# Token attention of an eight-stage transformer kernel: keys laid out block-diagonally in the moving operand of tiled score products in plain float32, all transfers of the keys issued by SyncE

## The chip, the cores and the metric

The kernel runs on one core of a Trainium2 chip. A core has five engines with instruction queues of their own: TensorE (PE; its weight loads are shown as PEld), VectorE (DVE), ScalarE (ACT), GpSimd (POOL) and SyncE (SP), which computes nothing and issues DMA transfers. ACT can issue transfers too. The engines meet through semaphores alone. The metric is the device time of one execution in microseconds, lower is better.

## The reference, cut to what matters

Eight images of 256 tokens with 256 channels pass through eight stages; the one before the last, `L1_attn_b` (stage B1 of the kernel), attends inside each token: its 32 half-heads of depth 8 attend to each other.

```python
q = _split_qk(x @ Wq.T, b, n) * SCALE      # b, n, 32 half-heads, depth 8
k = _split_qk(x @ Wk.T, b, n)
v = (x @ Wv.T).reshape(b, n, H, 2 * D).transpose(0, 2, 1, 3)
att = jnp.nan_to_num(jnp.einsum('bnqd,bnkd->bnqk', q, k))
att = jax.nn.softmax(att.astype(jnp.float32), axis=-1)
diff = att[:, :, :H, :H] - lam * att[:, :, H:, H:]
out = jnp.einsum('bnah,bhnd->bnad', diff, v)
out = out * jax.lax.rsqrt(jnp.mean(out * out, axis=-1, keepdims=True) + EPS) * (1.0 - LAM_INIT)
return out.reshape(b, n, DIM) @ Wo.T + bo
```

So each token has a 32 x 32 score matrix over a depth of 8, and an image has 256 of them.

## The kernel before, in words

The stages that matter are F5 (a feed-forward stage), B1 (the token attention) and F7 (the last feed-forward stage). Every engine runs one list of steps: `together` counts slots, and each stage has a function `at_slot(g)` that emits the steps due at a slot; `due(g, offset)` gives the image whose step with that offset falls there. An image has eight slots (`ROUNDS`), so a step with offset 9 of one image stands beside the step with offset 1 of the next. F5 and B1 overlap by a few slots, and B1 and F7 too. Engines execute strictly in that order, and each step first waits for semaphores (`wait(name, image, count)`). In what follows T is the end of an image's second score half on PE, and b an image.

**PE, per image in steady state.** The output product of image b-3 (`y_out`), the two halves of `turned` for b-1 (transposes the normalised probabilities), `x_turned` for b+2 (transposes its normalised input, so it waits for `xn` from DVE), `scores(b, 0)`, the two halves of `attend` for b-1, `scores(b, 1)`, `a_turned` for b-2, and the query, key and value products of b+2. A score half is 32 products, each over 96 rows: four tokens stand block-diagonally in the stationary operand `b1_Q`, and the 96 rows hold the three terms of a float32 product split in two float32r parts (high times high, low times high, high times low). A product gives 128 x 32 scores. `attend` is already tiled: each half is 16 products of 128 columns in plain float32, four column groups of 32 side by side (`tile_position=(0, 32 * i)`).

**DVE, per image:** `less_maximum(b, 0)` (clamp, row maximum, subtraction, three passes over 128 x 1024), `weights_of(b, 0)` (sum, reciprocal, factor, weighting), `less_maximum(b, 1)`, the low parts of a^T, Q and K, `weights_of(b, 1)`, the statistics of b+3, `square_sums(b-1)`, and `normalise(b+3)`. **ACT** copies results out of PSUM (with the high parts of Q and K), takes the exponentials (`probs`), and squares. **POOL:** `clipped(b-1)` (line 795, waits for the attention output that came back by DMA), `row_bias(b+2)` (line 765), `rstd_of(b+3)` (lines 750 and 752), then `token_heads(b-1)`, which ends in the step `hn`.

**Transfers, per image.** Q, K, V and the attention output change layout through DRAM. SP stores the split Q and K (`store`, four transfers each) and V, then issues, in this order: `load_out(b-1)` (four transfers, line 624), eight of the twelve of `load_q(b+1)` (line 604, each to 8 partitions), and `load_v(b)` (eight transfers, line 616). ACT issues the other four of `load_q` (line 1106) and both of `load_k` (lines 1119 and 1121). `b1_Q` is one buffer, cleared once by POOL, so `load_q(b+1)` waits for both score halves of b:

```python
def load_q(b):
    if b == 0:
        sp.wait_ge(stack_clear, 1)
    wait("scores", b - 1, TT)
    wait("qstore", b, 64)
```

The keys have two buffers.

Of the kernel before, what the change touches and what calls it, by code (L numbers as in the profile page):

```python
# [49 lines left out]
HALVES, DEPTH1 = 32, 8  # L50
GROUP = 4
# [33 lines left out]
def increments(st):  # L85
# [36 lines left out]
    if st.kind == "tokens":  # L122
        n.update(qp=1, kp=1, vp=1, qh=1, ql=1, kh=1, kl=1, vev=1, qstore=64, kstore=64, qload=16 * 3 * GROUP, kload=32)
# [27 lines left out]
def build(nc, T, out):  # L151
    ctx = ExitStack()
    with ctx:
# [35 lines left out]
        with nc.sbuf_tensor("b1_Q", [P, HALVES * GROUP * GROUPS], F32R) as b1_Q:  # L189
# [45 lines left out]
        xT = (sb("xT_h", [P, CT, S], F32R), sb("xT_l", [P, CT, S], F32R))  # L235
        QT = (sb("QT_h", [P, CT, S], F32R), sb("QT_l", [P, CT, S], F32R))
        KT = (sb("KT_h", [P, CT, S], F32R), sb("KT_l", [P, CT, S], F32R))
        V = sb("V", [P, TT, 16, 32])
        with nc.sbuf_tensor("b1_K2", [P, 2048], F32R) as b1_K2, nc.sbuf_tensor("b1_O", [P, GROUPS * 16], F32) as b1_O, \
                nc.sbuf_tensor("b1_V", [P, TT, C], F32) as b1_V, nc.sbuf_tensor("b1_DT", [P, BLOCKS, 64], F32) as b1_DT:  # L240
            pass
        Qs = sb("Qs", [P, 8 * 2 * S], F32R)
        Ks = sb("Ks", [P, 8, S], F32R)
# [10 lines left out]
        b1_P = V[:].rearrange("p a h d -> p (a h d)").rearrange("p (g b) -> p g b", g=GROUPS)  # L254
        tok_max, weight_sum = sb("m1", [P, HALVES]), sb("r1", [P, TT, HALVES])
        half_scale, half_sum = sb("half_scale", [P, 1]), sb("half_sum", [P, 64])
# [7 lines left out]
        b1_K = [Ks[:].rearrange("p g t -> p (g t)"), b1_K2[:]]  # L264
# [25 lines left out]
        q_groups = nc.dram_tensor("q_groups", [2, 2, GROUP, C, GROUPS], F32, kind="Internal").ap()  # L290
        o_groups = nc.dram_tensor("o_groups", [2, P, GROUPS * 16], F32, kind="Internal").ap()
        v_tokens = nc.dram_tensor("v_tokens", [2, S, C], F32, kind="Internal").ap()
        k_groups = nc.dram_tensor("k_groups", [2, 2, GROUP, C, GROUPS], F32, kind="Internal").ap()
# [177 lines left out]
        def _(sp):  # L471
# [25 lines left out]
            for s, st in enumerate(STAGES):  # L497
# [86 lines left out]
                if st.kind == "tokens":  # L584
                    def tokens(s):
                        wait = waits_of(sp, s)
                        def store(b, low, stored, loaded, n_loaded, parts, dram):
                            wait(low, b, 1)
                            wait(loaded, b - 2, n_loaded)
                            for term in range(2):  # L590
                                for c in range(CT):
                                    sp.dma_start(dram[b % 2, term, :, c * P:(c + 1) * P].rearrange("i p g -> p i g"),
                                                 parts[term][:, c, :].rearrange("p (i g) -> p i g", i=GROUP).bitcast(F32)).then_inc(sig.sem[stored], 16)

                        def load_q(b):
                            if b == 0:
                                sp.wait_ge(stack_clear, 1)
                            wait("scores", b - 1, TT)
                            wait("qstore", b, 64)
                            blocks = b1_Q[:].rearrange("p (h i n) -> p h i n", h=2, i=GROUP)  # L600
                            for t3, term in enumerate((0, 1, 0)):
                                for i in (0, 1, 2) if t3 < 2 else (0, 1):
                                    r = 32 * t3 + DEPTH1 * i
                                    sp.dma_start(blocks[r:r + DEPTH1, :, i, :].bitcast(F32),
                                                 q_groups[b % 2, term, i].rearrange("(d h a) g -> d h (a g)", d=DEPTH1, h=2)).then_inc(sig.sem["qload"], 16)
# [21 lines left out]
                        def at_slot(g):  # L627
                            for b in due(g, 9):
# [5 lines left out]
                            for b in due(g, -13):  # L634
                                store(b, "ql", "qstore", "qload", 16 * 3 * GROUP, QT, q_groups)
                            for b in due(g, -12):
                                store(b, "kl", "kstore", "kload", 32, KT, k_groups)
# [1800 lines left out]
```

## Time and profile before

| what | value |
|---|---|
| median of 3 runs | 1203.97 us (1200.27 to 1204.58) |
| profiled execution, first to last instruction | 1204.3 us (no other time of that execution is given) |
| first score product of B1 / end of the last | 799.74 us / 1034.79 us |
| first up product of F7 | 1044.35 us |

Times in the profile count from the first instruction. The chain of waits is the work that ended last, followed back; its rows give start, duration, engine, what is written, and the line. In the timeline a row gives start, duration, engine, line, operation, output<-input, shapes and count. "PEclk" is the granted clock of TensorE as a share of full speed: 1.00 is 2.4 GHz and 0.50 is 1.2 GHz. A plain float32 product leaves two MATMUL records, so `x64` of `attend` are its 32 products.

### The profile page before, as it was taken

What the parts mean: (1) busy time and instruction counts of PE and PEld (TensorE: products, weight loads), DVE (VectorE), ACT (ScalarE), POOL (GpSimd) and SP (SyncE); (2) the same over time, 40 slices, a digit from 0 to 9 for tenths busy, and PEclk for the clock granted to TensorE, in tenths of its full rate; (3) what the DMA queues carried; (4) which work ended last, traced back from release to release, by engine and by line L of the source; (5) the groups of instructions that cost most, each with busy time, mean ns of one, the idle gap of its engine ahead of it and who ended that gap; (6) DMA issues with size and microseconds to landing.
All of it is one profiled execution on the core that took longest, in us unless ns stands there. A gap on an engine that the chain in (4) does not pass through costs nothing.

```text
span 1204.3 us, 21333 instructions
## 1 busy us (share of the span) xinstructions
PE 1006.6 (84%) x8146; PEld 883.3 (73%) x8146; DVE 714.8 (59%) x1323; ACT 367.6 (31%) x663; POOL 319.5 (27%) x352
## 2 busy tenths in 40 slices
PE   3589988665779787788879999998888887799998
PEld 3466755445667665656658999998888887799998
DVE  4458775534667777876664554545566654644443
ACT  2136554422322222242333322321222221232222
POOL 4102220027754573221110031100333332330000
PEclk9569998886889989987768999976677775599999
DMA  8735340000120002554410000335666665210000
GB/s 231 213 117 169 125 117 24 2 1 18 28 79 1 1 1 65 172 175 124 134 33 1 2 1 1 74 78 105 122 132 131 132 132 88 36 36 10 19 18 19
DMA packets 147429, 89.38 MB, mean 74 GB/s; under 512 B 109632, under 2 KB 136256, under 8 KB 146560
## 3 DMA queue, kind: packets, MB, share of 16 engines
q1 hardware_dynamic: 142960, 70.45, 24.0%
q10 hardware_dynamic: 2944, 12.59, 3.6%
q0 software_dynamic: 1424, 4.98, 1.4%
q8 instruction: 65, 1.06, 0.4%
q14 instruction: 36, 0.29, 0.1%
HBM read 54.16 MB, written 33.55 MB: 73 GB/s over the span
## 4 chain that ended last, share of the span: by engine, by line
PE 63%; DVE 19%; issue 6%; ACT 4%; SPq 3%; DMA 2%; POOL 2%; DVEq 0%; ACTq 0%; POOLq 0%
PE SC L373 16%; PE SC L2145 9%; PE pb L373 8%; PE OT L373 7%; PE pa L373 4%; PE OT L1893 3%; DVE mx L1319 3%; PE SC L1846 2%; PE SC L1875 2%; PE OT L2172 2%; PE OT L2070 2%; PE pa L2340 2%; DMA b_Q<-q_groups 1%; DVE OS L1487 1%; DVE ON L1676 1%
## 5 line engine op out<-in xcount | busy, mean ns | idle before, releaser
L373 PE MATMUL SC<-xT_h,w_h 128*128 128x256 f32 x512 | 148.6, 290 | 10.0 <-DVE xT_l L1736 7.8
L373 PE MATMUL SC<-xT_l,w_h 128*128 128x256 f32 x512 | 146.9, 287 | 0.0
L373 PE MATMUL SC<-xT_h,w_l 128*128 128x256 f32 x512 | 146.1, 285 | 0.0
L373 PEld LDWEIGHTS SC<-xT_h,w_h 128*128 128x128 f32 x512 | 98.9, 193 | 13.4 <-DVE xT_l L1736 11.5
L1319 DVE TENSOR_REDUCE mx<-SC 128x4 f32<-128x1024 f32 x64 | 78.1, 1221 | 48.3 <-PE SC L1846 47.9
L373 PE MATMUL OT<-w,Qs 128*128 128x256 f32 x768 | 104.3, 285 | 2.2 <-DVE Qs L1746 1.4
L373 PEld LDWEIGHTS SC<-xT_h,w_l 128*128 128x128 f32 x512 | 99.1, 194 | 0.0
L373 PEld LDWEIGHTS SC<-xT_l,w_h 128*128 128x128 f32 x512 | 98.6, 193 | 0.0
L373 PEld LDWEIGHTS OT<-w,Qs 128*128 128x128 f32 x768 | 96.4, 191 | 2.8 <-DVE Qs L1746 1.6
L1742 DVE TENSOR_TENSOR hidden_f<-SC,silu_gate 128x512 f32<-128x512 f32 x64 | 44.1, 689 | 76.7 <-ACT silu_gate L1199 76.7
L1746 DVE TENSOR_TENSOR Qs<-hidden_f,Qs 128x512 fp32r<-128x512 f32 x64 | 44.7, 698 | 44.7 <-ACT Qs L1207 44.7
L1199 ACT ACTIVATE silu_gate<-SC 128x512 f32<-128x512 f32 x64 | 38.2, 597 | 100.2 <-PE SC L373 99.7
L2340 PE MATMUL pa<-ident,xn 128*128 128x128 f32 x192 | 35.0, 312 | 40.3 <-DVE xn L1295 21.1
L750 POOL TENSOR_SCALAR ve<-mv 128x2 f32<-128x2 f32 x32 | 7.2, 225 | 206.7 <-DVE mv L1272 117.1
L1568 DVE TENSOR_SCALAR pr<-SC 128x1024 f32<-128x1024 f32 x16 | 19.6, 1225 | 69.9 <-PE SC L2145 69.9
L2145 PE MATMUL SC<-b_K,b_Q 96*128 96x32 f32 x256 | 56.9, 375 | 4.3 <-DMA b_Q<-q_groups 4.3
L2145 PEld LDWEIGHTS SC<-b_K,b_Q 96*128 96x128 f32 x256 | 56.1, 310 | 5.9 <-DMA b_Q<-q_groups 4.7
L2145 PE MATMUL SC<-Ks,b_Q 96*128 96x32 f32 x256 | 56.7, 375 | 2.3 <-DMA b_Q<-q_groups 2.3
L2145 PEld LDWEIGHTS SC<-Ks,b_Q 96*128 96x128 f32 x256 | 56.1, 310 | 3.3 <-DMA b_Q<-q_groups 2.4
L2340 PEld LDWEIGHTS pa<-ident,xn 128*128 128x128 f32 x192 | 24.5, 157 | 45.8 <-issue 26.0
L1207 ACT ACTIVATE Qs<-hidden_f 128x512 fp32r<-128x512 f32 x64 | 40.4, 632 | 50.6 <-DVE hidden_f L1742 49.8
L946 ACT ACTIVATE a_pr<-SC 128x1024 f32<-128x1024 f32 x32 | 32.8, 1026 | 44.0 <-PE SC L1875 44.0
(413 smaller groups left out, 2693.7 us busy)
## 6 DMA issues: line engine op xcount, KB each, us to landing
Qs<-q_stack SPq DMA_DIRECT2D x56, 128.0 KB, 2.9
k_stack<-KT_h SPq DMA_DIRECT2D x16, 256.0 KB, 2.4
k_stack<-KT_l SPq DMA_DIRECT2D x16, 256.0 KB, 3.0
q_stack<-QT_h SPq DMA_DIRECT2D x16, 256.0 KB, 2.2
q_stack<-QT_l SPq DMA_DIRECT2D x16, 256.0 KB, 2.8
b_Q<-q_groups SPq DMA_DIRECT2D x64, 64.0 KB
o_groups<-b_O ACTq DMA_DIRECT2D x8, 512.0 KB, 2.9
Qs<-q_stack SPq DMA_DIRECT2D x56, 64.0 KB, 3.1
```

Of the source, the lines that this page charges most:

```text
L373: ins = pe.matmul(out_ap, left[a], right[b], start=first and n == 0, stop=last and n == len(terms) - 1, **more)
L946: act.activation(pr[(b * ROUNDS + r) % len(pr)][:], SC[1][:], ACT.Exp, scale=st.scale).then_inc(sig.sem["probs"], 1)
L1199: act.activation(silu_gate[:], SC[r % 2][:, 0:512], ACT.Silu).then_inc(sig.sem["g_silu"], 1)
L1207: act.activation(joined(hid[r % 2][0][:]), hidden_f[:], ACT.Copy).then_inc(sig.sem["g_hh"], 1)
L1319: dve.tensor_reduce(mx[:, t, m0:m0 + 16].rearrange("p (u g) -> p u g", u=2)[:, :, 2 * k:2 * k + 2], SC[0][:].rearrange("p (u g k) -> p u g ...
L1742: dve.tensor_tensor(hidden_f[:], SC[r % 2][:, 512:1024], silu_gate[:], ALU.mult).then_inc(sig.sem["g_hid"], 1)
L1746: dve.tensor_tensor(joined(hid[r % 2][1][:]), hidden_f[:], joined(hid[r % 2][0][:]).bitcast(F32), ALU.subtract)\
L1846: ins = pe.matmul(SC[0][:, 512 * u + S * (g % 2):512 * u + S * (g % 2) + S], Qr[b % len(Qr)][rows, g, t * P:(t + 1) * P], Kr[b % len(Kr)][ ...
L1875: ins = pe.matmul(to[:, c + t0:c + S], Kr[b % len(Kr)][rows, r, kt * P:(kt + 1) * P], Qr[b % len(Qr)][rows, r, t0:S], start=True, stop=True)
L1893: ins = pe.matmul(OT[0][32 * n:32 * n + 32, t0:S], Vr[b % len(Vr)][:, kt, 2 * r + u, :], p[:, u, kt, t0:S], start=kt == 0, stop=kt == 1, t ...
L2145: ins = pe.matmul(SC[h][:, 32 * n:32 * n + 32], b1_rows(Qg, g), b1_rows(Kg, g), start=True, stop=True)
L2340: ins = pe.transpose(ps[:, c * S + t * P:c * S + t * P + P], src[:, t, c * P:c * P + P], ident[:])
```

## The change

Scores become tiled products like those of `attend`. 16 tokens (`TOKENS`) of depth 8 fill the 128 rows of the contraction: the queries of 16 tokens stand in the stationary operand (128 x 32, `b1_Q`, now two buffers of 16 bunches), and their keys stand block-diagonally in the moving operand `b1_KD` (128 x 512 per bunch, one buffer, cleared once). A score half is 8 products of 512 columns in plain float32, in four column groups; an image has 16. Q and K are no longer split: ACT copies each out of PSUM once (`out`), the two subtractions on DVE go, and Q and K are stored by one transfer each, token by token. `load_q` is one transfer; `load_k` is sixteen, each to 8 partitions (`place_key`), all from SP, at the head of its slot. ACT issues no load any more. The scores now stand differently over the partitions, so the weighting on DVE is one pass of 128 x 1024 instead of two of 64 rows, and `turned` has 8 products a half instead of 4.

```diff
+        def place_key(eng, b, t, arrived):
+            eng.dma_start(b1_KD[DEPTH1 * t:DEPTH1 * t + DEPTH1, :, HALVES * t:HALVES * t + HALVES],
+                          k_tokens[b % 2].rearrange("(n t) (d a) -> t d n a", t=TOKENS, d=DEPTH1)[t]).then_inc(arrived, 16)
...
                         def load_q(b):
+                            wait("scores", b - 2, TT)
+                            wait("qstore", b, 16)
+                            sp.dma_start(b1_Q[:, b % 2], q_tokens[b % 2].rearrange("(n t) (d a) -> (t d) n a", t=TOKENS, d=DEPTH1))\
+                              .then_inc(sig.sem["qload"], 16)
+
+                        def load_k(b):
                             if b == 0:
                                 sp.wait_ge(stack_clear, 1)
                             wait("scores", b - 1, TT)
-                            wait("qstore", b, 64)
-                            blocks = b1_Q[:].rearrange("p (h i n) -> p h i n", h=2, i=GROUP)
-                            for t3, term in enumerate((0, 1, 0)):
-                                for i in (0, 1, 2) if t3 < 2 else (0, 1):
...
+                            wait("kstore", b, 16)
+                            for t in range(TOKENS):
+                                place_key(sp, b, t, sig.sem["kload"])
...
                         def at_slot(g):
+                            for b in due(g, -7):
+                                load_k(b)
                             for b in due(g, 9):
                                 load_out(b)
                             for b in due(g, -7):
...
-                    for b in due(g, -7):
-                        load_k(b)
-                    for b in due(g, -7):
-                        load_q(b)
...
-                    for n in range(HALVES):
-                        g = HALVES * h + n
-                        ins = pe.matmul(SC[h][:, 32 * n:32 * n + 32], b1_rows(Qg, g), b1_rows(Kg, g), start=True, stop=True)
+                    for n in range(2):
+                        for i in range(GROUP):
+                            of = 4 * i + 2 * h + n
+                            ins = pe.matmul(SC[h][32 * i:32 * i + 32, 512 * n:512 * n + 512], b1_Q[:, b % 2, of, :], b1_KD[:, of, :],
+                                            start=True, stop=True, tile_position=(0, 32 * i), skip_group_check=True)
```

On SP this is what an image in the middle of B1 issued before (bracketed are the semaphores that a row waits for; the later rows of a burst wait for nothing of their own):

```order
L624 DMA ON<-o_groups 64x16x16 [waits s_ostore,s_hn]
L624 DMA ON<-o_groups 64x16x16 x3
L604 DMA b_Q<-q_groups 8x2x1024 [waits s_scores,s_qstore]
L604 DMA b_Q<-q_groups 8x2x1024 x7
L616 DMA scratch<-v_tokens 16x32x16 [waits s_vstore,s_pv]
L616 DMA scratch<-v_tokens 16x32x16 x7
```

And this is what it issues now, over the same stretch:

```order
L304 DMA b_KD<-k_tokens 8x16x32 [waits s_scores,s_kstore]
L304 DMA b_KD<-k_tokens 8x16x32 x15
L636 DMA ON<-o_groups 64x16x16 [waits s_ostore,s_hn]
L636 DMA ON<-o_groups 64x16x16 x3
L608 DMA b_Q<-q_tokens 128x16x32 [waits s_scores,s_qstore]
L628 DMA scratch<-v_tokens 16x32x16 [waits s_vstore,s_pv]
L628 DMA scratch<-v_tokens 16x32x16 x7
```

The sixteen loads of the keys stand first and wait for the scores; the four loads of the attention output, which stood ahead of every wait for the scores, now stand behind them.

On PE the rows around the scores were, in the middle of B1:

```order
L2158 MATMUL OT<-half_sum,V 128x64 x8
L2340 MATMUL pa<-ident,xn 128x128 x4
L2145 MATMUL SC<-b_K,b_Q 128x32 x32
L2172 MATMUL OT<-scratch,b_DT 32x128 x32
L2145 MATMUL SC<-b_K,b_Q 128x32 x32
```

and they are now:

```order
L2143 MATMUL OT<-ident,V 128x64 x8
L2143 MATMUL OT<-ident,b_P 128x64 x8
L2326 MATMUL pa<-ident,xn 128x128 x4
L2131 MATMUL SC<-b_KD,b_Q 32x512 x8
L2158 MATMUL OT<-scratch,b_DT 32x128 x32
L2131 MATMUL SC<-b_KD,b_Q 32x512 x8
```

The order of the steps is the same; each score half went from 32 products of 32 columns to 8 of 512, and the transposes of the probabilities from 8 to 16.

## Rows read from the trace of the kernel before

**Rows 1.** Chain of waits, one period of B1: start, duration (us), engine, output, line, count.

```profile
902.77 7.05 PE SC L2145 x32
...
915.04 1.06 ACT pr L1085
...
923.61 6.83 PE SC L2145 x32
930.44 3.20 PE OT L2172 x64
933.64 7.05 PE SC L2145 x32
```

**Rows 2.** Chain of waits, end of B1 and start of F7.

```profile
964.40 7.06 PE SC L2145 x32
...
976.07 0.64 SPq L604
...
976.76 7.82 DMA b_Q<-q_groups
...
1027.73 7.06 PE SC L2145 x32
...
1044.35 1.86 PE SC L373 x7
```

**Rows 3.** Chain of waits, first two images of B1.

```profile
799.74 6.85 PE SC L2145 x32
806.59 2.75 PE OT L373 x12
...
830.28 6.90 PE SC L2145 x32
...
840.75 7.05 PE SC L2145 x32
```

**Rows 4.** Busy time by stretch: stretch, length, PE, PEld, DVE, ACT, POOL, granted clock, DMA, GB/s.

```profile
899.40:902.40 3.00, 3.00 (x61) 2.77 (x64) 2.87 (x3) 0.60 (x1) 0.00 (x1) 0.50 0.00 0
902.40:905.80 3.40, 3.40 (x27) 3.20 (x19) 2.14 (x3) 1.55 (x2) 0.00 (x0) 1.00 0.48 159
905.80:912.60 6.80, 6.80 (x33) 6.80 (x34) 4.53 (x7) 0.00 (x0) 0.40 (x1) 0.50 0.85 177
```

**Rows 5.** Chain of waits, both halves of attend for the last image, inside F7.

```profile
1055.66 1.93 PE OT L2172 x64
```

**Rows 6.** One line's instructions on SP: duration in ns min/median/max, first and last start.

```profile
L604 SPq DMA_DIRECT2D b_Q<-q_groups x64: 644/645/809, 769.9 to 1007.9; - x64
L552 SPq DMA_DIRECT2D Qs<-MT_h x12: 634/635/810, 65.8 to 218.0; - x12
L616 SPq DMA_DIRECT2D scratch<-v_tokens x64: 326/486/4773, 822.1 to 1038.0; - x64
```

**Rows 7.** Timeline of SP, bursts of transfers.

```profile
822.07 9.06 SPq L616 DMA_DIRECT2D scratch<-v_tokens  x8
...
906.68 3.13 SPq L624 DMA_DIRECT2D ON<-o_groups  x4
```

**Rows 8.** Timeline of POOL, one period of B1.

```profile
912.20 0.61 POOL L795 TENSOR_SCALAR ON<-ON 128x512 f32<-128x512 f32 x1 [12.79 <-DMA ON<-o_groups]
912.78 2.25 POOL L765 TENSOR_TENSOR x<-x,bo 128x512 f32<-128x512 f32 x1
920.69 0.23 POOL L750 TENSOR_SCALAR ve<-mv 128x2 f32<-128x2 f32 x1 [5.66 <-DVE mv L1544]
```

**Rows 9.** Timeline of DVE, second half of the first image of B1.

```profile
816.11 1.23 DVE L1568 TENSOR_SCALAR pr<-SC 128x1024 f32<-128x1024 f32 x1 [1.30 <-PE SC L2145]
...
822.66 1.22 DVE L1576 TENSOR_REDUCE r<-pr 128x32 f32<-128x1024 f32 x1 [0.26 <-ACT pr L1085]
...
824.58 1.39 DVE L1585 TENSOR_TENSOR V<-pr,r 64x512 f32<-64x512 f32 x2
```

**Rows 10.** DMA issues of the page: transfer, KB each, median us from issue to landing.

```profile
b_K<-k_groups ACTq DMA_DIRECT2D x4, 512.0 KB, 5.1
```

More of the change, by code:

```diff
@@ L235, in build @@
         xT = (sb("xT_h", [P, CT, S], F32R), sb("xT_l", [P, CT, S], F32R))
+        with nc.sbuf_tensor("b1_qt", [P, 2, TT * C], F32) as b1_qt, nc.sbuf_tensor("b1_kt", [P, 2, TT * C], F32) as b1_kt:
+            pass
         QT = (sb("QT_h", [P, CT, S], F32R), sb("QT_l", [P, CT, S], F32R))
@@ L242, in build @@
         Qs = sb("Qs", [P, 8 * 2 * S], F32R)
+        with nc.sbuf_tensor("b1_Q", [P, 2, BUNCHES, HALVES], F32) as b1_Q, nc.sbuf_tensor("b1_P1", [P, 1024], F32) as b1_P1:
+            pass
         Ks = sb("Ks", [P, 8, S], F32R)
@@ L586, in tokens, with store @@
                         wait = waits_of(sp, s)
-                        def store(b, low, stored, loaded, n_loaded, parts, dram):
-                            wait(low, b, 1)
+                        def store(b, made, stored, loaded, n_loaded, ring, dram):
+                            wait(made, b, 1)
                             wait(loaded, b - 2, n_loaded)
[L590 to L593, printed above, removed]
+                            sp.dma_start(dram[b % 2].rearrange("(t p) c -> p t c", p=P), ring[:, b % 2, :].rearrange("p (t c) -> p t c", t=TT))\
+                              .then_inc(sig.sem[stored], 16)
                         def load_q(b):
+                            wait("scores", b - 2, TT)
[3 more added lines that the diff above has]
+                        def load_k(b):
                             if b == 0:
@@ L727, in clear_blocks @@
                     pool.wait_ge(w2_l_done, HT // 2)
-                part = b1_Q[:, 2048 * n:2048 * n + 2048].bitcast(F32) if n < 4 else scratch[:, 2048 * n - 8192:2048 * n - 6144]
+                part = b1_KD[:, 4 * n:4 * n + 4, :] if n < 4 else scratch[:, 2048 * n - 8192:2048 * n - 6144]
                 step(pool.memset(part, 0.0))
@@ L1076, in high, with out @@
                     act.activation(joined(out[0][:]), ps[:], ACT.Copy).then_inc(sig.sem[done], 1)
+                def out(b, made, stored, ring, ps, done):
+                    wait(made, b, 1)
+                    wait(stored, b - 2, 16)
+                    act.activation(ring[:, b % 2, :], ps[:], ACT.Copy).then_inc(sig.sem[done], 1)
                 def v_out(b):
@@ L1582, in weights_of @@
                     wait("dT", b - 1, h + 1)
-                    for u in range(2):
-                        rows = slice(64 * u, 64 * u + 64)
-                        ins = dve.tensor_tensor(b1_P[rows, 32 * h:32 * h + 32, :], view(h)[rows, :, 16 * u:16 * u + 16],
-                                                spread(weight_sum[rows, h, :], 64, 16), ALU.mult)
-                    ins.then_inc(sig.sem["part"], 1)
+                    dve.tensor_tensor(b1_P[h].rearrange("p u g b -> p g u b"), view(h).rearrange("p g (u b) -> p g u b", u=2),
+                                      weight_sum[:, h, :].rearrange("p (g u b) -> p g u b", u=1, b=1).to_broadcast([P, HALVES, 2, 16]),
+                                      ALU.mult).then_inc(sig.sem["part"], 1)
                 def square_sums(b):
@@ L2113, in x_turned @@
                     wait("xn", b, TT)
-                    wait("kl", b - 1, 1)
+                    wait("kev", b - 1, 1)
                     if b < 2:
@@ L2156, in turned @@
                             whole(pe, F5, "g_xres")
-                    for n in range(4 * h, 4 * h + 4):
-                        ins = pe.matmul(OT[0][:, 64 * n:64 * n + 64], b1_P[:, 8 * n:8 * n + 8, :].rearrange("p g b -> p (g b)"), half_sum[:],
-                                        start=True, stop=True)
+                    for n in range(4):
+                        for u in range(2):
+                            ins = pe.matmul(OT[0][:, 256 * h + 64 * n:256 * h + 64 * n + 64],
+                                            b1_P[h][:, u, 8 * n:8 * n + 8, :].rearrange("p g b -> p (g b)"), own_half[:, u],
+                                            start=u == 0, stop=u == 1)
                     ins.then_inc(sig.sem["dT"], 1)
```

80 lines of the change are left out of this document (26 added, 54 removed).

## The prediction

> **What bounds the kernel now.** I read the chain of waits first, over B1 alone, because the diff touches nothing else that lasts. In steady state an image takes one period of the chain [rows 1]: the second score half ends at T = 902.77 + 7.05 = 909.82, the next image's at 933.64 + 7.05 = 940.69, so 30.9 us. Of these, 17.1 us are PE alone: score half 6.83, `attend` 3.20, score half 7.05. The other 13.8 us, from T to the next first half, run over products, the exponential on ACT, DVE, `rstd` on POOL and back to `x_turned`. For the last two images the row ahead of the first half is a transfer of the queries, which lands 7.82 us after its last issue [rows 2]; T goes from 964.40 + 7.06 = 971.46 to 1034.79 in two images, 31.7 us each. The first two images are shorter of waits: scores start at 799.74, the next image's at 830.28, and its T is 847.80 [rows 3]. Then I read the timelines of SP and POOL for what stands off the chain with little slack: the attention output (`load_out`) is issued at 906.68 [rows 7], before T, and POOL takes it up at 912.20 [rows 8], long before it is handed the statistics of image b+3 at 920.69. That slack of some 5 us is what the change uses up.
>
> **PE.** The new products are of the form of `attend`: plain float32, weights 128 x 32, four column groups. Both halves of `attend` stream 32 products of 128 columns; a score half streams 8 of 512, the same 4096 columns. So a score half costs what one `attend` (both halves) costs: 3.2 us at the lower clock [rows 1], 1.93 us at 2.4 GHz [rows 5]. Which clock? The old scores kept PE busy and yet ran at 0.50; `attend`, run at 0.50 from 899.4, was followed by a stretch at 1.00, and the old scores by 0.50 again [rows 4]. So tiled float32 products raise the clock. Since PE will stand idle before an image's scores, I take the first half cold with its fill (3.4 us), `attend` mixed (2.4 us), the second half at full speed (1.9 us): 7.7 us for what took 17.1. `turned` doubles its products; they run while PE waits for POOL, which covers them.
>
> **DVE and ACT.** Two subtractions per image go from DVE and the weighting becomes one pass over 128 x 1024, 1.24 us for 1.39. Through DVE alone the shortest way from one image's first half to the next is 3.4 for the scores, twice 3.75 for three passes [rows 9], twice 1.1 for the exponential [rows 1], twice 3.2 for the weights (822.66 to 825.97, less 0.15) [rows 9], and 4.3 from there to the scores at 830.28 [rows 3], together 23.8 us. That would be the period if nothing else were late. Nothing gained on ACT counts; it waits anyway.
>
> **SP is what is late next.** `load_k` now heads the slot and waits for T. Each of its sixteen transfers goes to 8 partitions. Both kinds of 8-row transfer in the trace cost SP the same, 645 ns and 635 ns, though one moves 64 KB and the other 8 [rows 6]; the pitch is 0.69 us (976.07 to 976.76) [rows 2]. So the keys take 16 x 0.69 = 11.0 us of issuing. `load_out` stands behind them, so POOL's `clipped` does too, and behind that in POOL's order `row_bias` and `rstd` of image b+3, without which `x_turned` and hence, in PE's order, the next scores cannot start. From T:
>
> - keys issued: 11.0
> - first issue of `load_out` to `clipped`: 912.20 - 906.68 = 5.5 [rows 7, 8]
> - `clipped` and `row_bias`: 912.20 to 915.03 = 2.8 [rows 8]
> - `rstd`, `xn`, `x_turned` to the first score: 920.69 to 923.61 = 2.9 [rows 1, 8]
> - hops between engines: 0.2
>
> This is 22.4 us to the first score, and 30.1 us with the 7.7 of PE: only 0.8 less than now. PE gains 9.4 us and SP gives 8.6 of it back. The keys themselves (landed some 5 us after the last issue [rows 10]) are in time. So are the queries, issued at 14.2 and, at the 5.1 us that a 512 KB load of 64 rows took [rows 10], landed at 19.4.
>
> **The ends of the stage gain more.** The first image has no `load_out` behind it. Its T is 799.74 + 3.4 + 2.75 (F5's last product between the halves [rows 3]) + 1.9 = 807.8; then keys 11.0 and queries 5.1 give 823.9 for the second image's scores, as late as the way through DVE (823.5). Its T is 831.6, against 847.80: 16.2 less. Four periods of 30.1 follow (`x_turned` of images 4 to 7): 3.2 less. The last two images have no `x_turned` ahead of their scores; there the queries end the wait, 11.0 + 3.1 [rows 7] + 5.1 + 0.2 = 19.4, and with 7.7 the period is 27.1 against 31.7: 9.1 less. B1 so ends 28.5 us earlier, at 1006.3. The way from there to F7 (1034.79 to 1044.35 [rows 2]) stays, but for 0.15. The profiled execution of 1204.3 becomes 1175.7, say 1176; its span stands 0.3 above the median of the runs, which is within the rounding of this sum.
>
> **Bounds.** The trace has no 8-row transfer of 128 short runs. From below, a 16-row load of 512 short runs took 486 ns [rows 6], a pitch of 0.53: six periods less 2.6, 1160. From above, the first burst of eight value loads took 9.06 us [rows 7], a pitch of 1.13. I take 0.69 because it is the 8 rows that the two equal prices share. The clock is the other bound: all of PE's part at the lower clock is 10.1 instead of 7.7, seven times 2.4 us, so 1193. A query load that lands 1.5 us sooner than that larger transfer gives 3 us more at the end.
>
> **Rivals.**
> - *The clock stays low* (1193): the old scores kept it at 0.50 [rows 4], and PE will now idle some 8 us an image. Against it stands what followed `attend` in the same rows. Chance 0.12.
> - *Issue is cheap* (1160): the sixteen issues cost what the value loads' did when nothing stood before them, 0.53. Then DVE's way and POOL's come close together. The equal 635 and 645 ns speak against it. Chance 0.08. The Trainium skill, DMA: Bandwidth & Descriptors, section "Issuing engines are not separate DMA queues", points this way: the time to start a transfer is usually small beside the transfer, so who issues hardly matters. No run here shows that for 16 KB transfers; the rows make the issue longer than the data.
> - *The queue of transfers backs up; slower.* An 8-row load of the queries landed 7.8 us after its last issue [rows 2], and value loads issued behind it stood for up to 4.8 us [rows 6]. If the sixteen loads of the keys stall each other so, every later transfer on SP slips with them, on six periods. The gain of 28.6 is gone when the pitch grows by 28.6 / 96 = 0.30, to 0.99; at 1.13 the time is 1176 + 42 = 1218. Against it: the keys are 256 KB where those queries were 768. Chance 0.10. The Trainium skill, same page, section "Rules for kernel authors", speaks against the change here: an outermost dimension of 8 confines a transfer to 8 of the 16 DMA engines.
> - *The four column groups don't overlap*: a score half is then four times as long, 13 us cold and 7.7 warm; the stage grows by about 7 x 16 us, to near 1280. `attend` already shows the overlap. Chance 0.03.
> - *No change*: some wait that I don't see (POOL's `hn`, the values' load) holds the period near 31 and the ends too. Chance 0.07.
>
> **How the numbers follow.** My forecast has 0.60. Faster is it, the clock and cheap issue: 0.80. Slower is the backed-up queue and the missing overlap: 0.13. Same is 0.07. Half a per cent, 6 us, is about what a measurement of this kernel can tell from no change. The range goes from the cheap issue with a little of the query load, 1158, to the cold clock with a pitch of 0.74 (six periods at 0.8), 1198; it leaves out what is slower or same, 0.2.
>
> **What would show it.** In the new chain: SP's line 304 at 0.69 us an issue, sixteen in a row right behind each T; POOL's clip waiting for the attention output and, directly behind it, bias, `rstd`, `xn`; PE rows of the scores at 1.9 to 3.4 us; period about 30 in the middle, 27 at the end; T of the second image near 832. I am wrong if the issue pitch is not near 0.69, if the clock stays at 0.50 through the scores, or if the chain in the middle runs over DVE instead of SP and POOL.

## The result

The changed kernel takes 1151.89 us (median of five executions, 1144.12 to 1153.1) against 1203.97 us before; the ratio is 0.9566 with a 95% interval of 0.9537 to 0.9596. The forecast was 1176 us, with a range from 1158 to 1198: the direction was right, the gain nearly twice what I gave (52.1 us for 28).

The profiled execution of the changed kernel is the fastest of its five (1144.12 us, span 1142.3 us), and it reached B1 13 us sooner than the profiled execution of before (786.2 against 799.5 us), through stages in which the change moves little but the clearing of a buffer. Over all the profiled kernels of this text, this point lay between 786 and 803 us. So B1 is compared by itself, from its first score product to F7's first up product: 244.9 us before (799.5 to 1044.35 [rows 2]), 193.8 us now, 51.1 less; the medians differ by 52.1.

### The profile page after: what moved, and what is told of

Its sections match the earlier page's. It is cut to its first block, busy times and chain, and to the rows that moved or that the text cites. A ratio compares the mean times of both kernels' runs of the same rounds, so it can differ in the third digit from the quotient of the medians.

```text
span 1142.3 us, 21020 instructions
## 1 busy us (share of the span) xinstructions
PE 925.3 (81%) x8018; PEld 780.9 (68%) x8018; DVE 700.7 (61%) x1291; ACT 368.6 (32%) x663; POOL 319.4 (28%) x352
## 3 DMA queue, kind: packets, MB, share of 16 engines
q1 hardware_dynamic: 145904, 66.26, 22.9%
## 4 chain that ended last, share of the span: by engine, by line
PE 56%; DVE 23%; issue 9%; ACT 5%; SPq 3%; POOL 3%; DMA 1%; DVEq 0%; ACTq 0%; POOLq 0%
PE SC L385 17%; PE pb L385 8%; PE OT L385 7%; DVE mx L1311 3%; PE pa L385 3%; PE OT L1880 3%; PE OT L2143 3%; PE SC L1833 2%; PE SC L1862 2%; PE OT L2057 2%; PE SC L2131 2%; PE pa L2326 2%; DVE OS L1479 1%; DVE ON L1663 1%; DVE pr L1564 1%
## 5 line engine op out<-in xcount | busy, mean ns | idle before, releaser
L385 PE MATMUL SC<-xT_h,w_h 128*128 128x256 f32 x512 | 148.0, 289 | 13.8 <-DVE xT_l L1723 11.5
L2326 PEld LDWEIGHTS pa<-ident,xn 128*128 128x128 f32 x192 | 24.9, 160 | 36.6 <-issue 26.1
L960 ACT ACTIVATE a_pr<-SC 128x1024 f32<-128x1024 f32 x32 | 32.8, 1024 | 46.7 <-PE SC L1862 46.7
L878 POOL TENSOR_SCALAR g_ve<-g_mv 128x2 f32<-128x2 f32 x16 | 3.9, 242 | 150.1 <-DVE g_mv L1708 149.6
L793 POOL TENSOR_TENSOR hr<-ssqe,half_pow 128x32 f32<-128x32 f32 x8 | 44.3, 5538 | 1.5 <-POOL ssqe L791 1.5
L2326 PE MATMUL OT<-ident,ON 128*128 128x128 f32 x96 | 17.8, 315 | 31.7 <-DVE ON L1663 18.4
L960 ACT ACTIVATE pr<-SC 128x1024 f32<-128x1024 f32 x32 | 32.8, 1024 | 33.1 <-PE SC L1862 33.1
L856 POOL TENSOR_SCALAR g_ve<-g_mv 128x2 f32<-128x2 f32 x16 | 3.5, 219 | 135.2 <-DVE g_mv L1655 134.9
```

What stands on the lines that cost most here:

```text
L385: ins = pe.matmul(out_ap, left[a], right[b], start=first and n == 0, stop=last and n == len(terms) - 1, **more)
L793: pool.tensor_tensor(hr0[:], ssqe[:], half_pow[:], ALU.pow).then_inc(sig.sem["hpow"], 1)
L960: act.activation(pr[(b * ROUNDS + r) % len(pr)][:], SC[1][:], ACT.Exp, scale=st.scale).then_inc(sig.sem["probs"], 1)
L2326: ins = pe.transpose(ps[:, c * S + t * P:c * S + t * P + P], src[:, t, c * P:c * P + P], ident[:])
```

## The profile after

The changed term first. The source view of SP's key loads; the columns are issues, shortest/median/longest in ns, first and last start:

```profile
L304 SPq DMA_DIRECT2D b_KD<-k_tokens x128: 291/323/1590, 756.4 to 948.9; - x128
```

An issue takes 0.323 us, not the 0.645 and 0.635 of [rows 6]. SP's timeline shows the bursts of sixteen; these are three of those in the middle (start, duration):

```profile
840.46 6.39 SPq L304 DMA_DIRECT2D b_KD<-k_tokens  x16
867.47 6.26 SPq L304 DMA_DIRECT2D b_KD<-k_tokens  x16
889.74 6.24 SPq L304 DMA_DIRECT2D b_KD<-k_tokens  x16
```

Six of the eight bursts take 5.8 to 6.4 us, 0.36 to 0.40 us an issue, the other two 7.55 and 7.08; I had 11.0. The expectations below go by 0.365, which is a short burst. The chain of waits over one period, image 1 to image 2 (images are counted from 0), with the rows in which it changes hands:

```profile
815.88 0.29 SPq L304
...
823.11 0.32 SPq L304
...
823.56 0.70 SPq L636
...
825.72 3.02 DMA ON<-o_groups
...
829.60 1.27 POOL x L779
...
831.36 0.72 POOL rstd L766
...
832.10 0.74 DVE xn L1544 x2
...
832.89 1.12 PE pa L2326 x4
834.01 2.84 PE SC L2131 x16
```

This is the chain that was forecast, link by link: T, sixteen key issues, the output's loads, the clip, `rstd`, `xn`, `x_turned`, scores. Its first link is short, 7.55 us for 11.0. But of the four middle periods it holds only this one. In the other three, and in the one behind them, the chain of waits runs elsewhere; this is image 4 to image 5:

```profile
896.58 1.24 DVE pr L1564
...
898.80 0.59 ACT b_V L1100
...
899.52 1.95 PE pb L385 x12
901.47 6.72 PE OT L2143 x32
908.19 0.85 PE pa L2326 x4
909.04 2.87 PE SC L2131 x16
```

Here `x_turned` stands behind `turned`, which takes 6.72 us, and `turned` behind the output product, which waits for V to be copied out of PSUM (ACT, line 1100), a copy that stands behind an exponential. The windows view of those stretches shows the clock (columns: stretch, its length, busy time of PE, PEld, DVE, ACT and POOL, then the granted clock, the busy share of the DMA engines and GB/s):

```profile
901.50:908.10 6.60, 6.60 (x33) 6.60 (x33) 3.50 (x9) 0.63 (x1) 6.08 (x6) 0.50 0.69 133
909.10:911.90 2.80, 2.80 (x24) 0.80 (x27) 0.69 (x1) 0.58 (x1) 2.42 (x3) 0.67 0.02 6
912.00:913.90 1.90, 1.90 (x68) 1.59 (x64) 1.87 (x2) 0.81 (x2) 1.11 (x2) 1.00 0.00 0
```

`turned` runs at 0.50 of full speed (1.2 GHz), the first score half comes in while the clock rises, and the rest is at 2.4 GHz. PE's own rows of the same image, from its timeline:

```profile
908.97 2.88 PE L2131 MATMUL SC<-b_KD,b_Q 128*32 128x512 f32 x16
911.68 1.92 PE L2158 MATMUL OT<-scratch,b_DT 128*32 128x128 f32 x64
913.43 1.89 PE L2131 MATMUL SC<-b_KD,b_Q 128*32 128x512 f32 x16
```

These answer to [rows 1, 4, 5]: 6.35 us from the start of the first half to T, for 17.1 before. Where the 51.1 us came from, with the forecast beside it (T(b) is the end of image b's second score half, read from PE's rows of the scores):

| stretch | before | forecast | after |
|---|---|---|---|
| first score product to T(1) | 48.3 | 31.9 | 29.4 |
| T(1) to T(5), four periods | 123.6 | 120.4 | 99.7 |
| T(5) to T(7), two periods | 63.3 | 54.2 | 48.9 |
| T(7) to F7's first up product | 9.6 | 9.4 | 15.8 |

The stage is 22.1 us shorter than forecast, and the four middle periods hold 20.7 of it, 24.9 us each instead of 30.1; the other three rows nearly cancel. Theory 1, then: the chain was right, and the price of a key issue was wrong by 0.325 us (0.365 for 0.69), sixteen times an image, 5.2 us a period. Theory 2: the issues are off the path now, as the second chain above suggests, and the agreement of 5.2 with 5.2 is chance.

## The experiments

Times are medians; "stage" is B1 from its first score product to F7's first up product in the profiled execution, "period" the mean from T(1) to T(5), "T to scores" the way from an image's T to the next image's first score product in these four periods.

| kernel | time, us | ratio to before (95%) | stage | period | T to scores |
|---|---|---|---|---|---|
| before | 1203.97 | 1 | 244.9 | 30.9 | 13.4 to 13.5 |
| the change | 1151.89 | 0.9566 (0.9537 to 0.9596) | 193.8 | 24.9 | 16.9 to 20.4 |
| 32 key issues | 1178.73 | 0.9763 (0.9721 to 0.9804) | 218.0 | 29.7 | 22.3 to 22.9 |
| 8 key issues | 1153.71 | 0.9584 (0.9550 to 0.9619) | 190.2 | 24.9 | 17.0 to 20.4 |
| output's loads first | 1150.26 | 0.9541 (0.9513 to 0.9569) | 188.0 | 24.0 | 16.9 to 17.9 |
| half of `turned` | 1148.37 | 0.9498 (0.9456 to 0.9541) | 186.6 | 24.1 | 17.2 to 18.0 |
| first scores ahead of `turned` | 1179.98 | 0.9780 (0.9751 to 0.9809) | 221.7 | 30.7 | 16.5 to 18.0 |
| F7's statistics early | 1154.61 | 0.9589 (0.9557 to 0.9621) | 190.9 | 24.9 | 16.9 to 20.9 |
| interleaved | 1152.54 | 0.9548 (0.9495 to 0.9600) | 192.3 | 24.6 | 17.6 to 18.5 |
| halves apart | 1143.60 | 0.9491 (0.9437 to 0.9545) | 191.1 | 24.7 | 13.2 to 14.8 |
| POOL reordered | 1182.21 | 0.9822 (0.9773 to 0.9871) | 217.5 | 29.0 | 13.7 to 21.4 |
| queries early | 1129.27 | 0.9391 (0.9339 to 0.9444) | 175.1 | 22.0 | 9.1 to 12.4 |

The two probe kernels further below run B1 of the change as it is; there the stage is 196.2 and 193.9 us and the period 25.3 in both. So one execution tells stages apart only where they differ by more than some 2 us, and periods by more than 0.4.

### Twice the issues, the same bytes

(Written short; the counts that the semaphores wait for follow the edit, here and in the run with 8.)

```diff
-            eng.dma_start(b1_KD[rows of t, :, columns of t], keys of t)
+            for m in (0, 1):
+                eng.dma_start(b1_KD[rows of t, 8 * m:8 * m + 8, columns of t], half of the keys of t)
```

> The changed kernel with each of the sixteen key transfers cut into two of half the bunches: the same bytes by 32 issues. Theory 1 (the forecast had the right chain, SP then POOL, and only the price of an issue wrong, 0.69 for the 0.365 us now seen): 32 issues at 0.365 are 11.7 us an image, what I had priced, so the middle periods go from 24.9 to about 30, the last two from 24.4 to about 27, and the time from 1152 to about 1180 (1172 to 1188). Theory 2 (the issuing is off the path now, the period is held by PE's `turned` and the way through DVE): periods stay within 1 us and the time within 8 us of 1152.

1178.73 us, periods of 30.0, 28.7, 30.0 and 30.0, then 25.9 and 26.6. SP's timeline of the burst, and the chain behind it:

```profile
859.75 11.81 SPq L305 DMA_DIRECT2D b_KD<-k_tokens  x32
871.75 2.73 SPq L637 DMA_DIRECT2D ON<-o_groups  x4
```

```profile
873.81 2.81 DMA ON<-o_groups
...
877.48 1.27 POOL x L780
...
879.25 0.74 POOL rstd L767
...
881.92 2.85 PE SC L2132 x16
```

With 11.8 us of issuing, the way from T to the scores is 22.3 us, where I had 22.4, and in all four middle periods the chain of waits is the one forecast. For the last two images the way is 19.0 and 18.8, where I had 19.4. This is my forecast with the issuing time that I had put into it: theory 1. That the whole comes as close, 1178.7 for 1176, is in part luck: the stretches up to T(7) are 4.2 us shorter than forecast and the way from there to F7 is 6.3 longer. Half the issues say where it stops:

```diff
-                            for t in range(TOKENS):
+                            for t in range(0, TOKENS, 2):
                                 place_key(sp, b, t, sig.sem["kload"])
```

> The changed kernel with every second key transfer left out, so half the keys of a token's bunch stay zero in the moving operand; 8 issues instead of 16, 2.9 us of SP less an image. Theory 1 (the time is the larger of two ways, over SP and POOL and over DVE, ACT and `turned`; at 16 issues they are nearly level, 24.0 being the second's): periods of 24, time 1146 to 1152. Theory 2 (the issues still set the period at 16): each period shorter by up to 2.9 us, 1130 to 1140.

1153.71 us, just past the end of theory 1's range and far from theory 2's, and the same period as with sixteen. From the second image's scores to the last's no row of SP stands in the chain of waits. So with sixteen issues the way over SP and POOL has just come level with another one, and making it shorter gives nothing.

### What sets the price of an issue

Two probes, each four dummy transfers of a form behind the last store, where nothing else runs. (The 37 to 39 us more that these kernels take are the probe and its waits.)

```diff
             sp.wait_ge(sig.sem["stored"], sig.total["stored"])
+            for form in range(8):
+                for t in range(4):
+                    sp.dma_start(destination of the form, source of the form).then_inc(probed_sem, 16)
+                sp.wait_ge(probed_sem, probed)
```

> The changed kernel with seven kinds of dummy transfer issued by SP behind the last store, four of each and a wait after each four: (0) exactly a key transfer, 8 rows of 16 runs, cut alike on both sides; (1) 8 rows of 2 runs into a cut destination from one unbroken piece of DRAM, as the old query loads; (2) the same with the source cut into the same runs; (3) 8 rows of one run, source unbroken; (4) a key's source into unbroken rows; (5) an unbroken source into a key's destination; (6) 32 rows of one run, source unbroken; (7) as 0 again. Theory 1 (SP pays for sides that are cut unlike): 0, 2, 7 about 0.32 us an issue, 1, 3, 4, 5, 6 about 0.64. Theory 2 (the number or length of the runs sets it): 1, 2, 3, 6 about 0.64, 0, 4, 5, 7 about 0.32. Theory 3 (load on the queue set it, not the form): all eight within 0.05 us of 0.32 in this quiet place.

The source view, a line for each form in the order 0 (with 7), 1, 2, 3, 4, 5, 6:

```profile
L683 SPq DMA_DIRECT2D b_unused<-k_tokens x8: 277/318/326, 1159.1 to 1185.1; - x8
L685 SPq DMA_DIRECT2D b_unused<-k_tokens x4: 644/666/748, 1161.9 to 1164.1; - x4
L687 SPq DMA_DIRECT2D b_unused<-k_tokens x4: 644/644/645, 1166.6 to 1168.6; - x4
L689 SPq DMA_DIRECT2D b_unused<-k_tokens x4: 293/294/297, 1171.0 to 1172.1; - x4
L691 SPq DMA_DIRECT2D b_unused<-k_tokens x4: 272/324/325, 1173.7 to 1174.7; - x4
L693 SPq DMA_DIRECT2D b_unused<-k_tokens x4: 646/649/652, 1176.5 to 1178.5; - x4
L695 SPq DMA_DIRECT2D b_unused<-k_tokens x4: 328/418/421, 1180.9 to 1182.2; - x4
```

None of the three theories stands. It is not the eight rows (0, 3 and 4 have eight rows and cost 0.29 to 0.32 us), not the load, and not the runs: forms 0 and 5 write the same 128 runs, and 5 costs twice as much. What 1, 2 and 5 share is a source whose rows and runs follow one another at one even step, while the destination needs two, rows and runs. (In form 2 the source is cut, but evenly.) The second probe was made to break this rule:

```diff
+  (2) runs of 32 with gaps of 32, even over rows and runs
+  (3) runs of 32 without gaps, a gap of 8 runs between rows
+  (4) 2 runs of 512 a row, a gap of 512 between rows
+  (5) 32 rows of 16 runs, cut as a key's     (6) 32 rows of 16 runs from one piece
```

> As the first probe, behind the last store, with other sources: (0, 8) a key transfer; (1) a key's destination from one unbroken piece; (2) the same destination from runs of 128 bytes with gaps of the same size, so that rows and runs still follow one stride; (3) runs adjacent in a row, but a gap between rows, so two strides; (4) 8 rows of 2 runs of 2 KB, gap between rows; (5) 32 rows of 16 runs, source cut as a key's; (6) 32 rows of 16 runs from one unbroken piece; (7) 8 rows of one 4 KB run. Theory 1 (SP pays double where the source falls on one stride and the destination doesn't): 1, 2, 6 dear, 0.64 us or more; 0, 3, 4, 7, 8 about 0.32; 5 between 0.35 and 0.5. Theory 2 (only an unbroken source is dear): 2 cheap too. Theory 3 (a source whose runs stand far apart is cheap): 1, 2, 3, 4, 6 all dear.

The source view, for forms 1 to 6:

```profile
L685 SPq DMA_DIRECT2D b_unused<-k_tokens x4: 646/670/749, 1159.1 to 1161.3; - x4
L687 SPq DMA_DIRECT2D b_unused<-k_tokens x4: 646/646/646, 1163.7 to 1165.7; - x4
L689 SPq DMA_DIRECT2D b_unused<-k_tokens x4: 281/320/323, 1168.1 to 1169.2; - x4
L691 SPq DMA_DIRECT2D b_unused<-k_tokens x4: 263/298/302, 1171.0 to 1172.0; - x4
L693 SPq DMA_DIRECT2D b_unused<-q_tokens x4: 308/485/492, 1173.9 to 1175.3; - x4
L695 SPq DMA_DIRECT2D b_unused<-k_tokens x4: 596/624/627, 1177.8 to 1179.8; - x4
```

Theory 1 has it right (form 6 alone lies a little under its 0.64): a gap between the rows of the source, and nothing else (form 3 against 1), halves the price. The old query loads had an unbroken source and two runs a row, so they were dear; a key's source has two steps, as its destination has, and is cheap. The row of before that had this form was the value loads, 16 rows of 32 runs at 486 ns [rows 6], which is what form 5 costs with as many runs. I had it, as the lower bound.

### What holds the period at 24 us

```diff
-                        for u in range(2):
+                        for u in range(1):
                             ins = pe.matmul(OT[0][...], b1_P[h][:, u, ...], own_half[:, u], start=..., stop=...)
```

> The changed kernel with one of the two products of each pair in `turned` left out, so the second softmax's half of every weight is not subtracted. Theory 1 (`turned` is not covered: in periods where it runs at the lower clock it stands on the chain ahead of the scores with 6.7 us; next behind it is the way over SP and POOL): three or four of the periods shorten by 2 to 3 us each, time 1140 to 1147. Theory 2 (the forecast: it runs while PE waits for POOL and is covered): 1150 to 1154.

1148.37 us, stage 186.6 instead of 193.8, and from T(0) to T(6) periods between 23.6 and 24.3 instead of 22.3 to 27.0. The long periods are gone, so `turned` did stand on the path; but the short ones are gone too, and the mean of the middle periods falls by 0.8 us only. What holds all four of them now is the forecast's chain. For the third image it has the keys from 832.39, the clip at 844.24, `rstd` at 846.85 and the scores at 849.50. T to scores is 17.2 to 18.0 us, and my sum gives 17.2 with 5.8 us of issuing and 17.8 with 6.4. The time sits just past the end of theory 1's range, and its interval touches that of the change: the stage shows the gain better than the time.

```diff
-                            for b in due(g, -7):
-                                load_k(b)
                             for b in due(g, 9):
                                 load_out(b)
+                            for b in due(g, -7):
+                                load_k(b)
```

> The changed kernel with the four loads of the attention output issued ahead of the sixteen key loads instead of behind them. Theory 1 (the keys delay POOL's clip and so the next image): the output's store lands some 3.5 us after T, so the clip comes about 3 us sooner, the keys some 5 us later but still before they are needed; the periods that the way over POOL holds get shorter, the ones that `turned` holds don't: 1142 to 1150. Theory 2 (the keys' own arrival holds the scores): the later keys cost up to 5 us in each of six periods, 1165 to 1182.

1150.26 us, just past theory 1's range, with an interval that overlaps that of the change, and seven periods between 23.6 and 24.8. The keys' later arrival costs nothing, which rules theory 2 out, and the gain is small (5.8 us of the stage), since the period ends at the same 24 us. In the first two periods that is the way through DVE alone, 23.8 us in the forecast. In the next four the chain of waits leaves DVE for ACT's copy of V, the output product and `turned`, and is as long.

```diff
+                    for b in due(g, -16):
+                        x_turned(b)
+                    for b in due(g, 0):
+                        scores(b, 0)
                     for h in range(TT):
                         for b in due(g, 8):
                             turned(b, h)
-                    for b in due(g, -16):
-                        x_turned(b)
...
+                    for b in due(g, 1):
+                        scores(b, 1)
```

> The changed kernel with the first score half ahead of both halves of `turned` on PE, so that `turned` and `attend` stand between the two score halves. Theory 1 (everything of the next image hangs from T, the end of the second score half): T comes 3 to 5 us later after the first half, and the 17 us from T to the next image's scores stay, so a period of about 27 and 1160 to 1170. Theory 2 (only what stands ahead of the first half counts): the cold `turned` leaves the chain, 1138 to 1146.

1179.98 us. T to scores stays at 16.5 to 18 us, and the scores to T grow to 11 to 17 us: theory 1, by more than I gave it. `x_turned` moved ahead together with the first half, so the scores still wait for POOL. SP loads the keys at T and POOL waits behind them, and as long as that is so, nothing long may stand between the two halves.

### The hand-over to F7

```diff
-                    for b in due(g, -7):
-                        rstd_of(b)
+                    for b in due(g, -10 if s == F7 and g == -10 else -7):
+                        if s != F7 or b > 0 or g == -10:
+                            rstd_of(b)
```

(and the same for the statistics on DVE).

> The changed kernel with the statistics and `rstd` of F7's first image moved ahead of POOL's `token_heads` of image 5 (on DVE and POOL). Theory 1 (DVE stands 3.2 us for F7's `rstd` right in front of the last image's weights, and F7's first up product follows DVE's work of the last image, not T): 2.5 to 3.5 us less, about 1149, with the gap from T to the first up product at about 12.5 instead of 15.8. Theory 2 (the gap has another cause, the stand is covered): 1151 to 1153, gap unchanged.

The gap from T(7) to F7's first up product fell from 15.8 to 13.8 us (theory 1 had 12.5) and the stage by 2.8; the time did not follow, 1154.61, with an interval that overlaps that of the change. A gain of 3 us is below what the time resolves, and I take only the gap as shown: it is 15.9 in both probe kernels, which run this stage as the change does, and 13.8 in the run with 8 issues too, where DVE doesn't stand for F7's `rstd` either. DVE's timeline of the changed kernel is what the edit went by:

```profile
960.05 1.22 DVE L1560 TENSOR_SCALAR pr<-SC 128x1024 f32<-128x1024 f32 x1 [1.20 <-PE SC L2131]
...
967.03 0.74 DVE L1718 TENSOR_SCALAR xn<-x,g_mv,g_rstd 128x256 f32<-128x256 f32 x2 [3.23 <-POOL g_rstd L880]
...
979.24 0.68 DVE L1723 TENSOR_TENSOR xT_l<-pa,xT_h 128x512 fp32r<-128x512 f32 x1
```

DVE takes up the last image's first score half at 960.05, stands 3.23 us for F7's `rstd` in front of that image's weights, and F7's first product waits for the last row. In the chain of waits of before, the last image's first half ends where this row starts:

```profile
1024.16 3.57 PE OT L2172 x64
```

### Towards a better version

```diff
+ SP: eight keys, load_out, eight keys, load_q        (was: sixteen keys, load_out, load_q)
+ ACT: v_out ahead of probs(b, 1)                     (was: behind it)
+ DVE: low part of the turned output ahead of less_maximum(b, 1)
+ F7's first statistics and rstd early
```

> The changed kernel with four moves: eight keys ahead of the output's loads and eight behind; the copy of V ahead of the second exponential on ACT; the low part of the turned output ahead of the second row maximum on DVE; and F7's first statistics and `rstd` early. Theory 1 (both ways that hold the period are cut, the one over DVE by the 3 us that the output product waits for V's copy): periods of 20 to 22, time 1125 to 1140. Theory 2 (another wait takes the place at once): periods stay near 24, 1145 to 1152.

1152.54 us, with a period of 24.6: theory 2. The chain of waits shows what took the place:

```profile
892.77 1.24 DVE b_P L1580
...
894.05 3.67 PE OT L2150 x16
897.72 0.85 PE pa L2333 x4
898.58 2.59 PE SC L2138 x16
```

The output product no longer delays PE, so PE waits for the last weights and stands idle from 890 to 894 us. Then the second half of `turned` (3.67 us) and `x_turned` (0.85) run at a granted clock of 0.50, and the first score half (2.59) while it rises; at 1.00 these are 1.95, 0.45 and 1.90 us in the trace of the change. What was saved ahead of the wait did not shorten the period. So that half of `turned` went behind the scores:

```diff
                     for b in due(g, 8):
                         turned(b, 0)
+                    for b in due(g, 0):
+                        scores(b, 0)
                     for b in due(g, 8):
                         turned(b, 1)
...
+ SP: sixteen keys first again
```

> From the interleaved version, but all sixteen keys first again, and on PE the first score half stands ahead of the second half of `turned`, of `x_turned` and of `attend`. Theory 1 (in the interleaved version PE waited for the last weights of an image with the clock fallen, then ran `turned` and `x_turned` cold ahead of the scores; with them behind the scores the way over DVE is 3 to 4 us shorter): periods of 21 to 23, stage 170 to 182 us from the first score product to F7's first up product, time 1130 to 1144. Theory 2 (T comes later, and the way over SP and POOL starts at T, as in the version with the scores first): periods of 25 to 28, 1158 to 1175.

1143.60 us, the top of theory 1's range, with an interval that just touches that of the change, but the periods (24.7) and the stage (191.1) are not what it expected. T to scores fell to 13 to 15 us, the scores to T grew, and the chain of waits names the next link:

```profile
883.62 4.67 DMA b_Q<-q_tokens
888.33 3.52 PE SC L2134 x16
```

The single load of the queries, issued behind the keys and the output's loads, lands 4.67 us later, and the scores start with it. A second version changes POOL's order as well:

```diff
+ POOL: rstd(b+3) ahead of the clip; token_heads(b-1) half an image later
+ DVE: square_sums(b-1) behind less_maximum(b+1, 0)
```

> The version with the halves apart, and POOL's `rstd` of image b+3 ahead of the clip of b-1, with the square sums (DVE) and `token_heads` (POOL) of b-1 half an image later. Theory 1 (the normalised input of image b+3 no longer stands behind SP's loads and the clip; DVE's own work of some 20 us an image is what is left): periods of 20 to 22, 1125 to 1140. Theory 2 (`token_heads`, 8 us of POOL, now comes too late for `a_turned`, which stands ahead of the projections on PE): periods of 24 or more, 1150 to 1175.

1182.21 us, theory 2 and past its range: `token_heads` (its power alone takes 5.47 us) came after T, `a_turned` on PE waited for it (31.2 us in three waits), and the projections behind `a_turned` waited too. So POOL went back, and the queries went to the front of SP's slot. They have two buffers and need not wait for T: in the middle of B1 they are stored at 860.41 and loaded at 863.38, with T at 867.11.

```diff
+                            for b in due(g, -7):
+                                load_q(b)
                             for b in due(g, -7):
                                 load_k(b)
                             for b in due(g, 9):
                                 load_out(b)
-                            for b in due(g, -7):
-                                load_q(b)
```

> The version with the halves apart, and the one query load (two buffers, stored a period before) issued ahead of the sixteen keys instead of behind the output's loads. Theory 1 (in the version with the halves apart the chain ran T, sixteen key issues, four output issues, the landing of the queries, scores; with the queries early only the keys' 5.9 us of issuing and their landing stand ahead of the scores): T to the next scores 9 to 11 us instead of 14, periods of 20 to 22.5, stage 172 to 182 us instead of 191, time 1124 to 1137. Theory 2 (DVE, which stands for POOL's `rstd` behind the clip, holds the period at 24 anyway): stage 186 to 191 us, time 1140 to 1146.

1129.27 us, ratio 0.9391 (0.9339 to 0.9444), and the stage at 175.1 us: theory 1, though T to scores reaches 12.4 us and not 11. Against the version with the halves apart this is the one edit, and the stage falls by 16 us. This version beats both kernels, the changed one by a clear gap between the intervals. The chain of waits is again the one of the forecast, shifted: SP, POOL's clip and `rstd`, `x_turned`, which now stands ahead of `attend` and not of the first half.

```profile
875.77 4.21 DMA ON<-o_groups
...
880.26 1.51 POOL ON L809
...
883.51 0.73 POOL rstd L766
...
885.07 0.66 PE pa L2331 x4
885.72 3.53 PE OT L2161 x64
```

## Why the prediction was wrong

- **The chain: right while the issues are dear.** T, keys, the output's loads, clip, bias, `rstd`, `xn`, `x_turned`, scores is what holds the four middle periods in the run with 32 issues, and with 11.8 us of issuing it takes the forecast's time (22.3 for 22.4). With half of `turned` gone it holds them at sixteen issues too, with 17.2 to 18.0. In the changed kernel itself it holds one of the four; the other three run over DVE, ACT's copy of V and `turned`. That is one of the signs by which I said that I would be wrong.
- **The failed step: "I take 0.69 because it is the 8 rows that the two equal prices share."** An issue costs 0.36 to 0.40 us in most bursts, and sixteen take 5.8 to 6.4 us for my 11.0. The eight rows are not the reason, as the probes show. The dear load of the queries has a source that follows a single step and a destination that doesn't, and that is dear in the probes. Line 552's transfer, from eight partitions into one, was not tried; why it costs the same stays open.
- **The sum redone.** With 0.365 (5.8 us an image) it gives four middle periods of 24.9 (20.8 less), the second image's scores at DVE's 823.5 instead of 823.9 (0.4 less), and the last two periods at DVE's 23.8 instead of 27.1 (6.6 less): 1175.7 - 27.8 = 1147.9, against 1151.9 measured. The 24.9 that was also measured agrees partly by chance: PE's part came out shorter than 7.7 us and the way from T longer than 17.2, because another way holds three of the four periods.
- **The bounds failed with it.** My lower end was the value loads' pitch, 0.53, without asking what their 512 runs cost; the probes give 0.32 for 128 runs and 0.485 for 512 of the same form. The rival "issue is cheap" was right in kind, and its 1160 stood on that end.
- **"They run while PE waits for POOL, which covers them": wrong.** `x_turned` stands behind `turned` in PE's order, so once SP's part was short, `turned` was on the longer way: in front of the scores of images 3 to 6, three times at 1.2 GHz with 6.72 us. It is worth little, 0.8 us a period with half of it gone, because the way over SP and POOL is right behind.
- **"The way from there to F7 ... stays, but for 0.15": wrong by 6.4 us.** F7's first product hangs from DVE. From the end of the last image's first score half to that product it was 20.2 us before (1024.16 to 1044.35) and is 20.0 now (959.99 to 979.98). T came 10.6 us after that end before, at 1034.79, and comes 4.2 us after it now: the gap grew because T moved, not the product. Before, DVE stood 2.11 us for the second half within this way; now it stands 3.23 us for F7's `rstd`, and 2.0 us of the gap went with that stand.
- **PE and its clock: right.** 7.7 us an image were forecast, 5.4 to 7.1 came; the second half runs in 1.9 us at a granted clock of 1.00 in every image. In the first image the first half was warm too (1.92, not 3.4) and F5's product between the halves was shorter, together 2.7 us less than forecast.
- **DVE's way of 23.8 us: right,** and it became a floor: 24.1 from T(0) to T(1), and 24.1 and 24.0 in the first two periods of the run with the output's loads first.
- **The queue did not back up.** The longest burst of sixteen took 7.55 us, a pitch of 0.47, not the 0.99 from which the rival decides. The Trainium skill, "DMA: Bandwidth & Descriptors", section "Issuing engines are not separate DMA queues", says that the time to start a transfer is usually small relative to the transfer. Here an issue is 0.32 us, and sixteen more of them for the same bytes cost 27 us, because they stand on the path: for many small transfers the measurement decides against leaning on the rule.

## What to carry to other kernels

Price a DMA issue by a row whose two sides are cut in the same way as the new one's, not by its row count; where that form is only there with more runs, its price is an upper end and not a lower one. When one link of a loop is shortened, list the next two ways through the loop with their lengths: here the ways over SP and POOL, over DVE, and over a cold `turned` lay within 3 us of each other. None of the edits to one of them alone won more than some 7 us of the stage; 19 us came in a version that changes all three, and which of its moves it needs was not tried. A gap measured from an event is fixed only if that event is what starts it.

## What was not expected of the hardware

- In the probes, loads from DRAM: SP issues an 8-row transfer of 128 runs in 0.32 us if the source needs two steps (rows, runs) like the destination, and in 0.65 us if the source follows a single step, unbroken or evenly cut. With 32 rows and 512 runs it is 0.485 against 0.624 us; with one run a row, an unbroken source is cheap as well (0.294 us for 8 rows, 0.418 for 32). A gap between the source's rows is enough to change the price.
- What is saved ahead of a wait on PE need not shorten the period: in the interleaved version PE idled 4 us, and the products of `turned` behind the wait took 3.67 us at a granted clock of 0.50, where the same products take 1.95 at 1.00 in the change.
